# Two-layer graph network on one core: the second layer's neighbour sum as a walk over edge tiles and node blocks

## The diff under test

The chunks per partition, `states1`, the patch and the last gathers go. The edges are taken as 1564 tiles of 128 consecutive edges, and the nodes as 98 blocks of 128. GpSimd gathers one tile of `h2_tab` rows after the other into a ring of 64 tiles in SBUF. A walk of 1661 steps passes over tiles and blocks: a step takes one (tile, block) pair, and the next goes to the next tile or to the next block. In each step ScalarE copies the tile from the ring to one of 6 fixed buffers, VectorE makes a 128x128 one-hot matrix of which edge belongs to which node, TensorE multiplies the two into PSUM, and VectorE adds the product to the block's sum in `near` (SBUF, transposed: features by nodes). Which tile and block a step takes is worked out on the chip from `last_tab`, and read from SBUF into registers, 11 steps at a time. Before the walk, `near` is filled with `(1+eps)` times the transposed `h2` rows. After it, 25 pieces of 4 blocks go through the dense layers. The order of the nodes differs, so the residual is stored to `x2_tab` and read back by blocks. GpSimd's tile 32 and later wait for `landed`, which SyncE raises after it has issued all loads of `h2_rows` and `nodes`.

```diff
-ARENA = 28600
+ARENA = 31176
+STAGE_AT = 26740
+TILES = -(-E // (4 * P)) * 4
+WALK = TILES + NODE_COLS - 1
+WALK_COLS = 1664
+WALK_PART = WALK_COLS // 4
+GROUP = 11
+RING = 64
+SUB = 4
+SUBS = 8
+STAGED, SELECTED, WALK_BANKS = 6, 4, 3
+BLOCKS_E = 4
...
+        QREST = STEPS - QS * P
+        cT = Carve(arena)
+        cT.at = STAGE_AT
+        src_rows = cT.take(QS + 1, P).bitcast(I32)
+        src_rows_f = cT.take(QS + 1, P)
+        idx_tiles = pen[:].bitcast(I32)
+        dst_tiles = keep
...
+        near = cD.take(NODE_COLS * P)
+        staged_rows = cD.take(STAGED, P)
+        select = cD.take(SELECTED, P)
...
+        ring = cD.take(RING, P)
+        block_row = src_all
...
+        def row_values(engine, row, at, n, most):
+            return nc.values_load_multi_w_load_instructions(row[0:1, at:at + n], engines=[engine], min_val=0, max_val=most,
+                                                            skip_runtime_bounds_check_because="rows are counts of 97 comparisons and masked tile numbers")[1]
...
+                sp.dma_start(by_group(x2_tab, g), nodes[:, bass.ds(g * G, G), :]).then_inc(x2_stored, 16)
...
-            def batch_d(i, first):
-                for k in range(2):
-                    n = i * 2 + k
-                    sp.wait_ge(sum_s, n + 2)
-                    settle(sp)
-                    sp.dma_start(by_step(states1)[:, bass.ds(n * B, B), :], rows[k]).then_inc(sums_out[k], 16)
-            repeat(sp, BPAIRS, batch_d)
...
+            for k in range(2):
+                sp.wait_ge(h2_stored[k], 16 * PAIRS)
+            sp.dma_start(u_i[0:NODE_COLS - 1, :], last_tab[P:(NODE_COLS - 1) * P + 1:P, :],
+                         allow_slow_non_contiguous=True).then_inc(tile_rows_in, 16)
+            whole, rest = by_tile(dst_tab)
+            sp.dma_start(dst_rows[:, 0:QS, :], whole).then_inc(tile_rows_in, 16)
+            sp.dma_start(dst_rows[0:QREST, QS, :], rest).then_inc(tile_rows_in, 16)
+            for g in range(2 * PAIRS):
+                if g > 1:
+                    sp.wait_ge(h2T_ps, g - 1)
+                sp.dma_start(h2_rows[g % 2], by_block(h2_tab)[:, g * G:g * G + G, :]).then_inc(h2_in[g % 2], 16)
+            sp.wait_ge(x2_stored, 16 * 2 * PAIRS)
+            for i in range(2):
+                sp.dma_start(nodes[:, i * PAIRS * G:(i + 1) * PAIRS * G, :], by_block(x2_tab)[:, i * PAIRS * G:(i + 1) * PAIRS * G, :])\
+                    .then_inc(tile_rows_in, 16)
+            for j in range(TILES // SUB):
+                sp.wait_ge(tile_in[j % SUBS], 16 * SUB * (j // SUBS + 1))
+                sp.sem_inc(landed, 1)
...
+            for m in range(0, N // P, STORE):
+                to = min(m + STORE, N // P)
+                sp.wait_ge(out_s, -(-to // BLOCKS_E))
+                sp.dma_start(out[m * P:to * P, :].rearrange("(m p) f -> p m f", p=P), nodes[:, m:to, :]).then_inc(out_stored, 16)
+            sp.wait_ge(out_s, PIECES_E)
...
+            nc.gpsimd.iota(step_i, [[1, WALK_COLS]], base=0, channel_multiplier=0).then_inc(walk_iota, 1)
+            nc.gpsimd.iota(tau_i, [[B, BATCHES]], base=B - 1 - RING, channel_multiplier=0).then_inc(walk_iota, 1)
+            nc.gpsimd.iota(block_i, [[1, 1]], base=0, channel_multiplier=1).then_inc(walk_iota, 1)
+            pool.wait_ge(turned_s, 2)
             for k in range(2):
                 pool.wait_ge(h2_stored[k], 16 * PAIRS)
...
-            def batch_d(i, first):
-                for k in range(2):
...
+            for t in range(TILES):
+                if t == RING:
+                    pool.wait_ge(rows_set, 1)
+                if t % B == 0 and t >= SUBS * SUB:
+                    pool.wait_ge(landed, (t + B) // SUB - SUBS)
+                if t >= RING and t % B == 0:
+                    read = pool.value_load(need_rows[0:1, t // B:t // B + 1], min_val=1, max_val=WALK)
+                    pool.wait_ge(staged, read)
                     settle(pool)
-                    for b in range(B):
-                        if b == B - 1 and not (first and k == 0):
-                            pool.wait_ge(carry_read, n)
-                            settle(pool)
-                        gather(rows[k][:, b, :], h2_tab, idx[k][:, b:b + 1], rows_in[k])
...
-
-            def group_e(i, first):
-                for k in range(2):
...
-            repeat(pool, PAIRS, group_e)
+                gather(ring[:, t % RING, :], h2_tab, idx_tiles[:, t:t + 1], tile_in[t // SUB % SUBS])
...
-            repeat(act, PAIRS, group_e)
+            act.wait_ge(tile_rows_in, 80)
+            nc.scalar.copy(dst_rows_f[:, 0:QS, :], dst_rows[:, 0:QS, :]).then_inc(tile_rows_s, 1)
+            nc.scalar.copy(dst_rows_f[0:QREST, QS, :], dst_rows[0:QREST, QS, :]).then_inc(tile_rows_s, 1)
+            act.wait_ge(turned_ps, 2)
+            nc.scalar.copy(dst_tiles[:, 0:QS * P], ps[:, 0:QS // 4, :].rearrange("p a b -> p (a b)")).then_inc(turned_s, 1)
+            nc.scalar.copy(dst_tiles[:, QS * P:STEPS], ps[:, QS // 4, 0:QREST]).then_inc(turned_s, 1)
+            act.wait_ge(rows_set, 1)
+            nc.scalar.mul(less_block.rearrange("p (a b) -> p a b", a=4), ps[:, 4:8, 0:WALK_PART], -float(P))\
+                .then_inc(less_block_s, 1)
+            for g in range(2 * PAIRS):
+                act.wait_ge(h2T_ps, g + 1)
+                nc.scalar.activation(near[:, g * GW:(g + 1) * GW], two_banks(g % 2 * 2)[0], ACT.Copy, scale=eps1[:])\
+                    .then_inc(near_set, 1)
...
+            for s0 in range(0, WALK, GROUP):
+                slots = row_values(mybir.EngineType.Activation, slot_row, s0, GROUP, RING - 1)
+                land = act.value_load(land_row[0:1, s0 // GROUP:s0 // GROUP + 1], min_val=1, max_val=TILES // SUB)
+                act.wait_ge(landed, land)
+                settle(act)
+                for s in range(s0, s0 + GROUP):
+                    if s >= STAGED:
+                        act.wait_ge(walk_ps, s - STAGED + 1)
+                    nc.scalar.copy(staged_rows[:, s % STAGED, :], column(ring, slots[s - s0])).then_inc(staged, 1)
...
+            for q in range(PIECES_E):
+                n = min(BLOCKS_E, NODE_COLS - q * BLOCKS_E) * P
+                act.wait_ge(mlp1_ps, q + 1)
+                if q > 1:
+                    act.wait_ge(mlp2_ps, q - 1)
+                nc.scalar.activation(relu_T[q % 2][:, 0:n], ps[:, q % 2, 0:n], ACT.Relu, bias=gb1[:]).then_inc(relu_s, 1)
...
+            def turn_rows(rows_f):
+                for q in range(QS):
+                    nc.tensor.transpose(ps[:, q // 4, q % 4 * P:q % 4 * P + P], rows_f[:, q, :], ident[:])
+                nc.tensor.transpose(ps[:, QS // 4, 0:QREST], rows_f[0:QREST, QS, :], ident[0:QREST, 0:QREST]).then_inc(turned_ps, 1)
...
+            pe.wait_ge(tile_rows_s, 2)
+            turn_rows(src_rows_f)
+            pe.wait_ge(turned_s, 2)
...
-            def group_e(i, first):
-                for k in range(2):
...
-            repeat(pe, PAIRS, group_e)
+            pe.wait_ge(tile_rows_s, 4)
+            turn_rows(dst_rows_f)
+            pe.wait_ge(passed_s, 2)
+            for a4 in range(4):
+                done = nc.tensor.matmul(ps[:, 4 + a4, 0:WALK_PART], ones[0:NODE_COLS - 1, :],
+                                        passed[0:NODE_COLS - 1, a4 * WALK_PART:(a4 + 1) * WALK_PART], start=True, stop=True)
+            done.then_inc(passed_ps, 1)
+            pe.wait_ge(turned_s, 4)
+            nc.tensor.matmul(ps[:, 3, P:P + BATCHES], ones[0:NODE_COLS - 1, :], over[0:NODE_COLS - 1, :],
+                             start=True, stop=True).then_inc(passed_ps, 1)
+            pe.wait_ge(rows_set, 1)
+            for g in range(2 * PAIRS):
+                pe.wait_ge(h2_in[g % 2], g // 2 * 16 + 16)
+                if g > 1:
+                    pe.wait_ge(near_set, g - 1)
+                for j in range(G):
+                    done = nc.tensor.transpose(two_banks(g % 2 * 2)[1][j], h2_rows[g % 2][:, j, :], ident[:])
+                done.then_inc(h2T_ps, 1)
+            pe.wait_ge(rows_set, 2)
+            for s in range(WALK):
+                pe.wait_ge(staged, s + 1)
+                pe.wait_ge(selected, s + 1)
+                if s >= WALK_BANKS:
+                    pe.wait_ge(added, s - WALK_BANKS + 1)
+                nc.tensor.matmul(ps[:, 8 - WALK_BANKS + s % WALK_BANKS, 0:P], staged_rows[:, s % STAGED, :],
+                                 select[:, s % SELECTED, :], start=True, stop=True).then_inc(walk_ps, 1)
...
+            def mlp1(q):
+                n = min(BLOCKS_E, NODE_COLS - q * BLOCKS_E) * P
+                if q > 1:
+                    pe.wait_ge(relu_s, q - 1)
+                nc.tensor.matmul(ps[:, q % 2, 0:n], gw1[:], near[:, q * BLOCKS_E * P:q * BLOCKS_E * P + n],
+                                 start=True, stop=True).then_inc(mlp1_ps, 1)
+            pe.wait_ge(added, WALK)
+            mlp1(0)
+            for q in range(PIECES_E):
+                if q + 1 < PIECES_E:
+                    mlp1(q + 1)
```

(183 more changed lines are left out.)

65 lines of the change are left out of this document (18 added, 47 removed).

## The program it belongs to

```python
def _layernorm(x, axis=-1, eps=1e-05):
    m = jnp.mean(x, axis=axis, keepdims=True)
    v = jnp.var(x, axis=axis, keepdims=True)
    return (x - m) / jnp.sqrt(v + eps)

def _L1_gnn_ref(feat, src, dst, eps, W1, b1, W2, b2):
    msgs = feat[src]                                   # 200,000 x 128
    neigh = jax.ops.segment_sum(msgs, dst, num_segments=feat.shape[0])
    h = (1.0 + eps[0]) * feat + neigh
    h = jax.nn.relu(h @ W1 + b1)
    out = h @ W2 + b2
    return out

h = jnp.maximum(_layernorm(x), 0.0)
x = x + _L0_gnn_ref(h, edge_index, ...)                # attention over edges, then a feed-forward part
h = jnp.maximum(_layernorm(x), 0.0)                    # "h2" in the kernel
x = x + _L1_gnn_ref(h, src, dst, eps, W1, b1, W2, b2)
```

## Baseline

| what | value |
|---|---|
| time, median of 3 runs (range) | 4881.09 us (4879.42 to 4881.69) |
| the profiled execution's own time | 4889.38 us |
| its span in the profile | 4887.8 us |
| GpSimd (POOL) busy | 3451.6 us, 71% |
| VectorE (DVE) busy | 2872.1 us, 59% |
| ScalarE (ACT) busy | 534.0 us, 11% |
| TensorE (PE) busy | 488.8 us, 10% |
| chain that ended last | POOL 37%, issue 19%, DVE 16%, DMA 16%, DVEq 6%, PE 4% |
| stage D, first gather | 2729.75 us |
| stage D, last sums stored and stage E begun with the patch | 4727.62 us |

### Profiler output for the unedited kernel

The page is one execution under the profiler, slowest core; times in us unless marked ns, Lnnn a source line. Parts: engine busy times, 40 slices in busy tenths (PEclk is TensorE's granted clock), DMA queues, the critical chain, the costliest instruction groups (busy, mean ns, idle before and its releaser), DMA issues.

```text
span 4887.8 us, 25937 instructions
## 1 busy us (share of the span) xinstructions
PE 488.8 (10%) x2321; PEld 352.9 (7%) x2321; DVE 2872.1 (59%) x7335; ACT 534.0 (11%) x1354; POOL 3451.6 (71%) x3609
## 2 busy tenths in 40 slices
PE   4610000000000000000188200000000000000005
PEld 2410000000000000000166100000000000000003
DVE  7837988988888898889687222222222222222224
ACT  4400000000000000000166200000000000000002
POOL 4677777777777777777554577777777777777766
PEclk9655555555555555555599655555555555555558
DMA  9995666666666666666422233333333333333334
GB/s 360 381 364 171 217 212 212 215 214 212 212 212 213 212 216 214 212 210 214 134 84 83 75 103 103 103 104 103 103 103 103 103 103 103 104 103 103 103 97 137
DMA packets 233382, 810.42 MB, mean 166 GB/s; under 512 B 66752, under 2 KB 93408, under 8 KB 183102
## 3 DMA queue, kind: packets, MB, share of 16 engines
q1 hardware_dynamic: 79484, 463.98, 24.8%
q0 software_dynamic: 139072, 331.82, 23.4%
q10 hardware_dynamic: 14722, 13.70, 0.8%
HBM read 455.06 MB, written 354.21 MB: 166 GB/s over the span
## 4 chain that ended last, share of the span: by engine, by line
POOL 37%; issue 19%; DVE 16%; DMA 16%; DVEq 6%; PE 4%; ACT 1%; SPq 1%; POOLq 0%; ACTq 0%
POOL arena L628 37%; DVE arena L1822 10%; DMA q_edges<-arena 6%; DMA arena<-h_tab,idx 5%; DMA arena<-kv_tab,idx 3%; DVEq L1623 2%; PE ps L1227 2%; DMA states<-arena 2%; DVE arena L1578 1%; DVEq L1615 1%; DVE arena L1590 1%; PE ps L1238 1%; DVEq L1820 1%; DMA arena<-states,node_idx 1%; DVE ps L1655 1%
## 5 line engine op out<-in xcount | busy, mean ns | idle before, releaser
L628 POOL DMA_INDIRECT arena<-h_tab,idx x1568 | 1487.6, 949 | 530.7 <-issue 476.3
L628 POOL DMA_INDIRECT arena<-kv_tab,idx x1568 | 1487.2, 948 | 510.6 <-issue 505.1
L1822 DVE SCALAR_TENSOR_TENSOR arena<-arena,keep 128x128 f32<-128x128 f32 x1568 | 551.2, 352 | 1446.8 <-DMA arena<-h_tab,idx 1332.0
L1590 DVE SCALAR_TENSOR_TENSOR arena<-arena,keep,ps 128x128 f32<-128x128 f32 x1568 | 538.8, 344 | 87.1 <-issue 3.7
L1531 DVE SCALAR_TENSOR_TENSOR ps<-ps,keep,arena 128x128 f32<-128x128 f32 x1567 | 550.1, 351 | 18.8 <-issue 1.5
L628 POOL DMA_INDIRECT arena<-states,node_idx x196 | 195.4, 997 | 149.9 <-DVE node_idx L1766 89.7
L1578 DVE TENSOR_TENSOR arena<-arena,ps 128x1024 f32<-128x1024 f32 x196 | 230.4, 1217 | 57.0 <-DMA arena<-kv_tab,idx 56.2
L1123 ACT COPY idx<-src_all 128x16 int32 x96 | 19.5, 204 | 1941.6 <-DVE arena L1822 1941.6
L1655 DVE TENSOR_TENSOR ps<-arena,ps 128x2048 f32<-128x2048 f32 x98 | 224.2, 2288 | 0.0
L1618 DVE TENSOR_REDUCE ps<-arena 128x128 f32<-128x2048 f32 x98 | 224.1, 2286 | 0.1
L1197 PE MATMUL ps<-arena,ones 128*128 128x512 f32 x4 | 3.8, 1101 | 2062.3 <-DVE arena L1556 2062.3
(11 more groups left out here) (226 smaller groups left out, 1798.5 us busy)
## 6 DMA issues: line engine op xcount, KB each, us to landing
states<-arena SPq DMA_DIRECT2D x98, 1152.0 KB, 5.3
q_edges<-arena SPq DMA_DIRECT2D x98, 1024.0 KB, 6.2
arena<-q_edges SPq DMA_DIRECT2D x98, 1024.0 KB, 7.9
states<-arena SPq DMA_DIRECT2D x98, 1024.0 KB, 4.2
arena<-kv_tab,idx POOLq DMA_INDIRECT x1568, 2.8
arena<-h_tab,idx POOLq DMA_INDIRECT x1568, 2.5
kv_tab<-arena ACTq DMA_DIRECT2D x14, 896.0 KB, 11.4
arena<-kv_tab SPq DMA_DIRECT2D x14, 448.0 KB, 4.7
```

What stands on the lines that cost most here:

```text
L628: pool.indirect_dma_start(to, None, tab, bass.IndirectOffsetOnAxis(ap=at, axis=0)).then_inc(done, 16)
L1590: done = nc.vector.scalar_tensor_tensor(rows_n[:, b, :], rows_n[:, b - 1, :] if b else carried, keep[:, n * B + b:n * B + b + 1], weighed[ ...
L1822: done = nc.vector.scalar_tensor_tensor(rows[k][:, b, :], behind, keep[:, n * B + b:n * B + b + 1], rows[k][:, b, :], ALU.mult, ALU.add)
```

## Measured

The kernel needs nearly the same time, 0.46% less.

The changed kernel takes 4857.68 us (median of 8 runs, 4856.49 to 4859.56) against 4880.62 us of the kernel before beside it: a ratio of 0.9954, 95% interval 0.9943 to 0.9965. It is faster by 23 us; the forecast was 56 us, and 4857.68 lies inside the stated range of 4770 to 5080.

A forecast was written before the change was run, and what follows sets the result against it. GpSimd's gathers were taken as the bound: from about 2800, 1532 at 1.254 us reach 4721; 12, 80 and 5 us more give a span near 4820, less 7 is 4815, plus 10 is 4825 us, range 4770 to 5080.

The forecast's parts named there:

- The gathers are the bound of the old stage, and stay: Stage D: GpSimd's gathers follow each other every 1.26 us; 1564 of 1568 stay, so the neighbour sum gets no shorter.
- the tail of 160 us: Behind the last gather, the store of sums, the patch and 98 gathers go: 160 us, from 4728 to 4888.
- GpSimd waits at tile 32 until about 2800: From 2769 GpSimd waits for SyncE's h2 reloads: 14 loads of about 3.5 us behind some 25 us of preparing rows.
- A step takes 1.03 us and so fits under 1.18: Walk on VectorE: pick 0.23, drain 0.07, address 0.15, add 0.29, waits 0.1, register loads 0.19 us; GpSimd allows 1.18.
- last steps 12: End of the walk: landing and the last group of 11 steps take 12 us after the last gather at 4721.
- the loads, 0.19 us a step: VectorE in the walk: two register loads of about 1 us per 11 steps, 0.19 us a step.
- the allowance for slower fetching of the long unrolled code: Added to the whole time at the end of the sum: 10 us, taking 4815 to 4825 us.
- The dense layers and the store take 85 us: After the walk: 25 pieces with TensorE's work as in stage E, 80 us, and 5 us for the last store.
- 7 us off between the span and the time: End of the sum: measured time lies about 7 us below the span, so 4815 us from a span near 4820.
- a walk of 1.4 us a step: Addresses and waits on TensorE's product in series; walk sets the pace, 2325 us from 2805, time near 5210; slower 0.32.

## Review

### Why the direction held and the gain was under half of the forecast

**Main cause of the outcome.** The new stage is set by VectorE, which stops once in 11 steps of the walk to load 22 registers from SBUF, and does nothing for 5.0 us in three groups of four and for 2.5 us in the fourth. A step of the walk so takes 1.213 us, where GpSimd's gathers would allow 1.176 on average, and the walk ends at 4806.7 us, 72 us behind the last gather. With VectorE's registers replaced by constants of the program (so without its loads and its address arithmetic from registers, and with sums added to other blocks than those of the edges) the kernel took 4770.7 us, 87 us less than 4857.7, in one run; with the rows laid out so that every load of 11 registers starts at a multiple of 16 bytes, and everything still computed, its ratio to the kernel before went from 0.9954 to 0.9784, about 83 us.

**The gathers are the bound of the old stage, and stay.** Held. A gather takes 0.94 us and 0.30 us of issue as before, 1564 of them, one every 1.249 us where the forecast had 1.254.

**What goes is the tail of 160 us.** Held, with a price in front. From the last stored sum at 4728 us the kernel before needed 160 us; the new one needs 50 us after its last add. But the walk ends 79 us later than the sums did: its first pick (the making of a one-hot matrix, with which a step begins) came 64 us after the last h2 row was stored, against 1 us to the first gather before, and 1661 steps at 1.213 us are 2015 us against 1998. So the span is 31 us shorter (4887.8 to 4857.1), and the median time 23 us: the profiled execution of the kernel before took 4889.38 us, 9 us more than the median of 4880.62, that of the new one 4858.80, 1 us more.

**GpSimd waits at tile 32 until about 2800.** The size held, it went on at 2796.35, with some luck in the parts. The forecast had 25 us of preparing rows and 14 loads of 3.5 us each. Measured were 21 us (to 2750) and 33 us more until the last of the 14 loads was issued (2783), and then 12.5 us, which the forecast had left out, for issuing the two reloads of the residual. And the wait was counted in the wrong place. With the wait taken away alone the kernel took 4861.4 us, no less; GpSimd then only filled the ring and waited there. Taken away beside aligned loads it was worth 27 us.

**A step takes 1.03 us and so fits under 1.18.** This step failed, and with it the end of the walk: by the forecast 4743 us (last gather 4721, last steps 12, allowance 10), measured 4806.7, 64 us later. Inside a group the estimate was good as a sum, 0.84 us for all but the loads against 0.80 measured, though its parts were not: a pick took 0.40 us and not 0.23, and an address from registers 0.05 to 0.06 us and not 0.15. The term that was mis-sized is the loads, 0.19 us a step by the forecast and 0.41 measured (1.213 less 0.80). It took the 1.03 us of a load of one register, from an earlier stage, for the price of a load of 11. In the changed kernel (duration in ns, min/median/max; one register on ScalarE, then the address arithmetic on VectorE):
```profile
L1186 ACTq TENSOR_LOAD <-arena x151: 277/282/293, 2789.4 to 4789.8; - x151
...
L1940 DVEq FUSED_REGOPS  x1661: 46/46/53, 2792.0 to 4804.7; - x185
...
L1948 DVEq FUSED_REGOPS  x1661: 57/64/64, 2797.5 to 4806.3; - x185
```
So one register took 0.28 us. On VectorE 11 registers took 1.29 us from a start on a 16-byte boundary, 117 ns each, and 2.50 us from another, 228 ns each. The Trainium skill ("Runtime: NRT & Kernel Launch", "Instruction fetch mechanics") has about 200 ns a register, for loads from HBM. Here the rows lie in SBUF, and what decides is the measured price.

With constants in place of VectorE's registers the walk ended at 4718.8 us, 24 us before the 4743 of the forecast. Of these, 14 us are the last gather, at 4707.04 and not 4721 (1.249 us a gather, and a wait that ended earlier). The other 10 us are the allowance for slower fetching of the long unrolled code: no run shows that term, and the last add ended 12 us behind the last gather, as forecast without it.

**The dense layers and the store take 85 us.** Mis-sized the other way: 50 us, from 4806.7 to 4857.1. Windows of the changed kernel, one in the walk and two behind it (from:to, length, busy us and count of PE, PEld, DVE, ACT and POOL, granted clock, DMA share, GB/s):
```profile
3500.00:4500.00 1000.00, 632.68 (x1650) 413.98 (x1650) 511.09 (x1650) 222.21 (x824) 746.74 (x793) 0.50 0.20 53
...
4806.00:4811.00 5.00, 4.38 (x8) 2.09 (x8) 1.16 (x3) 1.07 (x2) 0.00 (x0) 0.50 0.00 0
4811.00:4850.00 39.00, 39.00 (x222) 28.48 (x221) 28.00 (x44) 14.80 (x23) 0.00 (x0) 0.99 0.47 135
```
TensorE ran without a gap and at the higher of its levels, 0.99 of 2.4 GHz, and was busy for 46 us from 4807 to 4857. The 34 and 32 us that the estimate took over came from a stage with gaps, at 0.76 on average from 4728 to 4888 us. How much of the 35 us is the clock's and how much the gaps' and the allowances', no run separates. In the walk, with gaps of 5 us for each long pair of loads, the clock stayed at 0.50. The Trainium skill ("TensorE: Matmul & The Clock Gate", "What's actually happening") says that the lower clock is the default and that activity releases it. The trace agrees for the dense layers, where the clock went from 0.50 to 0.99 with the engine busy for 4.4 of 5.0 us and then without a gap; the products of the walk, 633 us of 1000, came with 0.50 throughout.

**What luck there was.** The walk ended 64 us later than forecast and the layers took 35 us less. The forecast also took 7 us off between the span and the time; that was a misreading, as it set the median of 4881.09 us against the span of an execution that itself took 4889.38. Of one execution the time lies 1.6 us above the span (4889.38 and 4887.8), and the measured median of 4857.68 lies 0.6 us above the profiled 4857.1: 8 us more than the forecast had it, of which its roundings upward covered 4. So 64 less 35 and 4 more are the 33 us between 4825 and 4857.7. The direction held only by the second miss: with 85 us behind this walk the time would be near 4893 us (an estimate: 4857.7 and 35), slower than before.

**The strongest way to the other side was a walk of 1.4 us a step.** The mechanism was the right one to fear, a walk slower than the gathers, but in its mild form, and its reason was another: not addresses and TensorE's products in series (the add waited for a product 13 times in 1661, 6.9 us in all), but the loads.

### What to carry to other kernels

When a loop with one bound gets a second chain beside it, work out both rates per unit of work from all that stops each engine, and stretch by stretch where the work per item changes: 1.213 us a step against 1.176 moved the end of the walk from 4718.8 us (without the loads) to 4806.7, and VectorE's busy time (0.69 us a step) showed neither rate. Price registers loaded from SBUF by their number and their start address, and begin each read of 11 of them at a multiple of 16 bytes. Taking a wait away from an engine that isn't the bound is worth nothing until the bound has moved: the same edit gave nothing (4861.4 us against 4857.7) and then 27 us.

### What was not expected of the hardware

The start address alone changed the time of an 11-register load by a factor of two: 1.29 against 2.50 us on VectorE, 1.20 against 2.39 us on ScalarE. With a row pitch of 44 bytes one load in four was short; with 48 bytes all of a row were short or all long, after whether the row began on a 16-byte boundary or 8 bytes past it. Why is not shown. Loads of a single register, whose starts moved on by 4 bytes from group to group, took 277 to 293 ns at every start. A busy TensorE is no sign of a bound: it had work for all 8.8 us of a group's 11 steps at the lower clock, and with aligned loads or none at the same clock the walk was fast enough all the same.
